# Attention plus mixture of experts on eight cores: seven silus by ScalarE, another order of SyncE, VectorE and GpSimd work up to step 16, maxima transposed through the up bank

**Profile.** One profiled execution on the slowest core, in us unless ns is written; L12 is line 12 of the kernel. 1 busy time (PEld: TensorE's weight loads), 2 busy tenths in 40 slices (PEclk: granted clock), 3 DMA queues, 4 the chain that ended last, 5 costly groups with the idle time before them and its releaser, 6 DMA issues.

```text
span 180.3 us, 3543 instructions; the slowest of 8 cores (171.4 to 180.3 us)
## 1 busy us (share of the span) xinstructions
PE 157.2 (87%) x970; PEld 92.7 (51%) x970; DVE 114.7 (64%) x261; ACT 84.8 (47%) x154; POOL 71.1 (39%) x80
## 2 busy tenths in 40 slices
PE   6679589969968899498879999999999999999982
PEld 5458358636534355143545655555554565555531
DVE  0558885539699488648447876696766679335412
ACT  3065837325654245136666535644344553546320
POOL 2232710046599990453154422522325222352200
PEclk9999955599999999969999999999999999999999
DMA  3899100000395669944404140340403244000001
GB/s 107 216 338 328 50 11 2 0 0 15 94 217 165 146 125 168 260 129 110 117 17 95 28 120 23 94 117 5 116 21 100 72 107 117 5 0 0 2 4 58
DMA packets 9223, 16.67 MB, mean 92 GB/s; under 512 B 1444, under 2 KB 2340, under 8 KB 9076
## 3 DMA queue, kind: packets, MB, share of 16 engines
q1 hardware_dynamic: 8772, 15.88, 34.2%
q10 hardware_dynamic: 432, 0.56, 1.0%
HBM read 14.63 MB, written 1.70 MB: 91 GB/s over the span
## 4 chain that ended last, share of the span: by engine, by line
PE 62%; DMA 7%; issue 7%; DVE 7%; SPq 5%; POOL 4%; ACT 4%; DVEq 0%; ACTq 0%; POOLq 0%
PE YB L627 12%; PE MB L566 8%; PE UB L437 6%; PE MSB L546 5%; DMA WB<-wide 5%; PE GB L437 4%; PE GB L438 4%; PE GB L439 3%; PE UB L438 3%; PE UB L439 3%; SPq L353 3%; DMA x_all<-x 3%; PE MB L576 2%; PE MSB L551 2%; PE MB L572 2%
## 5 line engine op out<-in xcount | busy, mean ns | idle before, releaser
L846 POOL TENSOR_TENSOR chain<-chain,WB 128x512 f32<-128x512 f32 x32 | 40.7, 1280 | 54.2 <-DVE chain L1022 47.1
L1016 DVE SCALAR_TENSOR_TENSOR chain<-chain,GB 128x512 f32<-128x512 f32 x34 | 23.3, 686 | 33.9 <-ACT chain L749 33.9
L987 DVE TENSOR_REDUCE MX<-MSB 128x4 f32<-128x1024 f32 x32 | 39.0, 1218 | 2.6 <-PE MSB L546 2.6
L736 ACT ACTIVATE PT<-MSB 128x1024 f32<-128x1024 f32 x32 | 32.6, 1019 | 16.7 <-PE MSB L551 11.1
L749 ACT ACTIVATE chain<-GB 128x512 f32<-128x512 f32 x34 | 20.3, 597 | 40.0 <-PE GB L439 39.9
L627 PE MATMUL YB<-chain,wd 128*128 128x512 f32 x68 | 34.5, 598 | 2.4 <-POOL chain L846 2.4
L437 PE MATMUL GB<-xs,wm 128*128 128x512 f32 x34 | 22.2, 652 | 3.7 <-DVE chain L1016 2.4
L1022 DVE SCALAR_TENSOR_TENSOR chain<-chain,UB 128x512 f32<-128x512 f32 x34 | 23.2, 682 | 2.1 <-PE UB L439 1.9
L546 PE MATMUL MSB<-K,Q 24*128 24x256 f32 x128 | 16.5, 333 | 1.7 <-DVE MX L987 1.2
L566 PE MATMUL MB<-PT,V 128*9 128x256 f32 x256 | 17.7, 395 | 0.0
L437 PE MATMUL UB<-xs,wm 128*128 128x512 f32 x34 | 17.3, 510 | 0.0
(11 more groups left out here) (136 smaller groups left out, 212.6 us busy)
## 6 DMA issues: line engine op xcount, KB each, us to landing
WB<-wide SPq DMA_DIRECT2D x32, 256.0 KB, 4.3
stage<-moe_w SPq DMA_DIRECT2D x2, 768.0 KB, 12.7
wd<-moe_w SPq DMA_DIRECT2D x1, 1088.0 KB, 13.0
spill<-qk SPq DMA_DIRECT2D x4, 256.0 KB, 4.7
K<-spill SPq DMA_DIRECT2D x12, 64.0 KB
Q<-spill SPq DMA_DIRECT2D x12, 64.0 KB
WB<-moe_w SPq DMA_DIRECT2D x1, 640.0 KB, 10.2
Q<-NM SPq DMA_DIRECT2D x32, 2.0 KB
```

The lines of the kernel that those rows point to most:

```text
L736: act.activation(PT[:, u % 2, hp, :], MSB[:, 2:4, :].rearrange("p e c -> p (e c)"), ACT.Exp, scale=1.0 / float(np.sqrt(np.float32(HD)))).t ...
L846: pool.tensor_tensor(chain[:, m % CHAIN, :], chain[:, m % CHAIN, :], WB[:, wide_slot(m), routed_rank[m] % 2, :], ALU.mult).then_inc(c_done, 1)
L987: v.tensor_reduce(place, MSB[:, 0:2, :].rearrange("p e (q c) -> p e q c", q=QB), AX.X, ALU.max).then_inc(mx_used, 1)
L1016: v.scalar_tensor_tensor(ch, ch, 1.0, GB[:, :], ALU.add, ALU.mult).then_inc(a_done, 1)
```

**Old kernel.**

- time, median of 3 (lowest to highest): 183.87 us (181.94 to 184.48)
- profiled execution: span of its slowest core, core 1: 180.3 us
- spans of the 8 cores in it: 171.4 to 180.3 us
- mean granted clock by core: 0.949 to 0.982
- PE / DVE / ACT / POOL busy, core 1: 87% / 64% / 47% / 39%

**Computes.**

```python
x = layernorm(x)                      # (32, 256, 128); xn below
q, k, v = rope(xn @ Wq.T + bq), rope(xn @ Wk.T + bk), xn @ Wv.T + bv      # 16 heads of 8
attn = softmax(q @ k.T / sqrt(8)) @ v @ Wo.T + bo
# 32 experts of 64, plus a shared expert of 128; 4 experts chosen per token from 2 of 4 groups
hidden = silu(xn @ gate_w.T) * (xn @ up_w.T)
moe = sum(weight * (hidden @ down_w.T)) + shared(xn)
out = x_in + attn + moe
```

**Patch.**

- The first seven units take silu in one ScalarE instruction; VectorE makes only the product with UB, and the next gate product waits for ScalarE alone.
- The Silu warm-up takes the place of the Tanh warm-up, between the two copies of x.
- The maxima are transposed into UB in place of MB, ahead of that step's up product; ScalarE negates them ahead of the unit's activation. The back transpose of the attention output is issued ahead of the up product.
- SyncE spreads routing weights ahead of the spill and of the restacking of the late K and Q, and the restacking goes out in four parts, one a step.
- The weights are split one step earlier; GpSimd does splits and rope ahead of the weighting; VectorE does the first product with UB ahead of the routing's top eight.

```diff
+SPILL, LOAD = (5, 8), (7, 11)
+SILUS = 7
-SPLIT_LEAD = 2
+SPLIT_LEAD = 3
...
-            def load_stack(n):
-                sp.wait_ge(spilled[n], 32)
+            def load_stack(n, h):
+                if h == 0:
+                    sp.wait_ge(spilled[n], 32)
...
-                sp.wait_ge(misc_used, misc["max", u] + 1)
+                sp.wait_ge(nm_done, u + 1)
...
-                for n in range(2):
-                    if s == 5 + 4 * n:
-                        spill_out(n)
-                    if s == 7 + 4 * n:
-                        load_stack(n)
                 done = sum(1 for m in range(MU) if 0 <= weigh_step[m] < s)
                 while spreads < NT * PAIRS // 2 and ...:
                     spread(spreads)
                     spreads += 1
+                for n in range(2):
+                    if s == SPILL[n]:
+                        spill_out(n)
+                    if LOAD[n] <= s < LOAD[n] + GH:
+                        load_stack(n, s - LOAD[n])
...
-            def turn_max(u):
+            def turn_max(u, m):
+                wait(pe, b_done, m)
                 pe.wait_ge(mx_used, 2 * (u + 1))
-                return pe.transpose(MB[:, 0:P], MX[:, u % 2, :], ident)
+                pe.transpose(UB[:, 0:P], MX[:, u % 2, :], ident).then_inc(mt_done, 1)
...
             def gate(m):
-                wait(pe, a_done, m)
+                if m <= SILUS:
+                    wait(pe, t_done, m)
+                else:
+                    pe.wait_ge(a_done, m - SILUS)
                 first(m, 0, GB, g_done)
             def up(m):
                 wait(pe, b_done, m)
+                wait(pe, nm_done, sum(len(turned_at(s)) for s in range(unit_step[m] + 1)))
                 first(m, 1, UB, u_done)
...
                 for use in uses_scored(s):
                     turn(use, values)
+                for use in uses_upped(s):
+                    turn(use, turn_out)
                 if m is not None:
                     up(m)
...
-                for use in uses_upped(s):
-                    turn(use, turn_out)
...
-                act.activation(chain[:, m % CHAIN, :], GB[:, :], ACT.Tanh, scale=0.5).then_inc(t_done, 1)
+                if m < SILUS:
+                    act.activation(chain[:, m % CHAIN, :], GB[:, :], ACT.Silu).then_inc(t_done, 1)
+                else:
+                    act.activation(chain[:, m % CHAIN, :], GB[:, :], ACT.Tanh, scale=0.5).then_inc(t_done, 1)
...
-            for i in range(NT):
-                keep_x(i)
+            keep_x(0)
+            act.activation(unused[:, 1:2], eps[:, :], ACT.Silu)
+            keep_x(1)
             for e in range(EARLY_SPLITS):
                 split_expert(e)
-            act.activation(unused[:, 1:2], eps[:, :], ACT.Tanh)
...
+                for n in turned_at(s):
+                    negate(n)
                 if m is not None:
                     tanh(m)
-                for _, n in uses_gated(s):
-                    negate(n)
...
             for s in STEPS:                        # GpSimd
-                for m in weighed_at(s):
-                    weighted(m)
+                if s == 0:
+                    weigh_chosen(0)
                 for e in split_at(s):
                     split_expert(e)
-                if s == 0:
-                    weigh_chosen(0)
...                                                # rope_late, rest_qk
+                for m in weighed_at(s):
+                    weighted(m)
...
             def times_up(m):
                 v.wait_ge(u_done, m + 1)
-                v.wait_ge(a_done, m + 1)
-                v.scalar_tensor_tensor(ch, ch, 0.5, UB[:, :], ALU.mult, ALU.mult).then_inc(b_done, 1)
+                if m < SILUS:
+                    v.wait_ge(t_done, m + 1)
+                    v.tensor_tensor(ch, ch, UB[:, :], ALU.mult).then_inc(b_done, 1)
+                else:
+                    v.wait_ge(a_done, m - SILUS + 1)
+                    v.scalar_tensor_tensor(ch, ch, 0.5, UB[:, :], ALU.mult, ALU.mult).then_inc(b_done, 1)
...
             open_route(0)
+            times_up(0)
             first_eight(0)
-            gated(0)
-            times_up(0)
             group_mask(0)
-            gated(1)
             times_up(1)
...
-                if s >= 0 and m is not None:
+                if m is not None and m >= SILUS:
                     gated(m)
```

More of the change, by code:

```diff
@@ L132, in program, with turned_at @@
     STEPS = range(-UNITS_AHEAD, max(WO_STEP[-1] + 2, down_step[-1] + 2))
-    def uses_gated(s):
-        return [("max", s // 2 - 1)] if s % 2 == 0 and 1 <= s // 2 <= AU else []
+    def turned_at(s):
+        return [s // 2 - 1] if s % 2 == 0 and 1 <= s // 2 <= AU else []
     def uses_scored(s):
@@ L156, in program @@
     for s in STEPS:
-        for use in uses_gated(s) + uses_scored(s) + uses_upped(s) + uses_last(s):
+        for use in uses_scored(s) + uses_upped(s) + uses_last(s):
             misc[use] = len(misc)
-    assert len(misc) == 3 * AU + 2 * B + NT + 1
+    assert len(misc) == 2 * AU + 2 * B + NT + 1
     unit_at = {s: m for m, s in enumerate(unit_step)}
+    units_before = lambda s: sum(1 for at in unit_step if at < s)
     weighed_at = lambda s: [m for m in range(MU) if weigh_step[m] == s]
@@ L291, in program @@
         rs_done = sem("rs_done")
+        mt_done = sem("mt_done")
+        nm_done = sem("nm_done")
         misc_done = sem("misc_done")
@@ L344, in spill_out @@
                     sp.dma_start(spill[n, t], raw(src[:, n, :])).then_inc(spilled[n], 16)
-            def load_stack(n):
-                sp.wait_ge(spilled[n], 32)
+            def load_stack(n, h):
+                if h == 0:
+                    sp.wait_ge(spilled[n], 32)
                 place = (K4, Q4)[n]
[L350 to L354, removed]
+                for t, part in enumerate(((0, 0, 1), (0, 1, 0))[n]):
+                    r = QUAD * h + HD * t
+                    sp.dma_start(raw(place[r:r + HD, :, T:2 * T]),
+                                 spill[n, part].rearrange("(g h d) c -> h d g c", g=GROUPS, h=GH)[h]).then_inc(stack_in[n], 16)
             def put_max(u):
                 b, g = divmod(u, GROUPS)
-                sp.wait_ge(misc_used, misc["max", u] + 1)
+                sp.wait_ge(nm_done, u + 1)
                 for q in range(QB):
@@ L646, in _ @@
                     gate(m)
-                for use in uses_gated(s):
-                    turn(use, turn_max)
+                for n in turned_at(s):
+                    turn_max(n, units_before(s))
                 p = s if 0 <= s < PSTEPS else None
@@ L668, in _ @@
                     turn(use, TURNS[use[0]])
-            pe.wait_ge(a_done, MU)
+            pe.wait_ge(a_done, MU - SILUS)
             turn_y(NT - 1, GB).then_inc(y_turned, 1)
@@ L725, in negate @@
                 wait(act, m_in[u % 2], 16 * QB * (u // 2))
-                read(("max", u), NM[:, u % 2, :], MB[0:QB * GH, 0:P], scale=-1.0)
+                act.wait_ge(mt_done, u + 1)
+                act.activation(NM[:, u % 2, :], UB[0:QB * GH, 0:P], ACT.Copy, scale=-1.0).then_inc(nm_done, 1)
             def exponentials(k):
@@ L984, in maxima @@
                 if hp == 0 and u >= 2:
-                    v.wait_ge(misc_done, misc["max", u - 2] + 1)
+                    v.wait_ge(mt_done, u - 1)
                 place = MX[:, u % 2, 0:QB * GH].rearrange("p (q h) -> p h q", q=QB)[:, 2 * hp:2 * hp + 2, :]
```

**Outcome.** Faster: a run takes 5.6% less time than it did.

| | before | after |
|---|---|---|
| time, median of 4 (lowest to highest) | 184.18 us (181.94 to 186.41) | 173.14 us (172.58 to 173.79) |
| ratio, 95% interval | | 0.944 [0.934, 0.954] |
| profiled execution: span of the slowest core | 180.3 us (core 1) | 172.0 us (core 2) |
| spans of the 8 cores | 171.4 to 180.3 us | 166.8 to 172.0 us |
| PE / DVE / ACT / POOL busy, that core | 157.2 / 114.7 / 84.8 / 71.1 us | 151.5 / 109.9 / 85.3 / 71.5 us |

What follows compares the result with a forecast made beforehand. TensorE was taken to bound the kernel from about 90 us, leaving gains between 15 and 90 us. Waits of 5.9 us, less 2.9 coming back, plus 1.0 for the table load, gave 4.0: 183.9 to 179.9 us, range 174.5 to 184.0.

Steps and rivals of the forecast that it cites:

- SyncE's order, priced by one core's wait: Between 15 and 90 us on core 1: spreads issued first remove TensorE's 2.4 us wait for a weighted product.
- The silu frees GB before VectorE's routing work: Between 15 and 90 us: GB is free once ScalarE has read it, so TensorE's 2.4 us wait goes.
- The new place of the first table load: Load moves from the Q and K rounding path into ScalarE's wait for x: up to 1.3 us, 1 counted.
- The clock: Core 1, 25 to 40 us, granted 0.63: some 4 us more if the fall goes on slow cores; not summed.
- Half of the sum, 2.9 us, comes back: Later waits end last, and maxima in UB put the up product behind VectorE and ScalarE: 2.9 us lost.
- From 90 us on nothing changes: From about 90 us TensorE, busy 28.6 of 30 us, bounds the kernel; no product goes, so the length stays.
- The way to the other side: Router's tanh needs another table: four more 1.28 us loads early, plus UB waits, give 186 us; slower by over 2%: 0.10.

**Why the prediction was wrong.**

**The outcome and its main cause.** The kernel became 11.0 us faster, from 184.2 to 173.1 us, ratio 0.944 [0.934, 0.954]. No single edit carries it. The largest part is SyncE's order, which puts the spreading of the routing weights ahead of the restacking transfers: with the old order alone put back the kernel took 177.7 us on the mean in place of 173.2, 4.5 us more. By ratios to the kernel before on the same chip, 0.982 in place of 0.944, it is some 7 us of 184. With the maxima back in the bank MB it took 175.7 us, with the silus alone undone 174.4, with GpSimd's old order 173.9. SyncE's order and the maxima stand clear of the changed kernel's 172.6 to 173.8 us; the silus (173.5 to 175.4) do not. The mean of the eight cores' spans, which scatters less, gives 2.8, 2.3, 2.0 and 1.0 us for the four, 8.1 together, where the whole change took 6.7 us against the kernel before on one chip and 9.0 on the other. On the slowest core alone SyncE's order stands out as it does; over all cores the parts are more alike. The kernels did not all run on one chip, so a difference of a microsecond between them is not shown.

**Direction, right; size, too small.** The prediction was 179.9 us, 4.0 us less, with a range down to 174.5. The measured 173.1 lies below it. Two terms of the sum were too small, and one thing counted as a cost was a gain.

**SyncE's order, priced by one core's wait: the term that failed most.** The prediction gave the spread weights 2.4 us, TensorE's wait on core 1, and then halved it. The order is worth 4.5 us on the slowest core. With only it put back TensorE waited 3.1 to 7.4 us for weighted products over the eight cores, where in the changed kernel it is 1.4 to 2.3 and before it was 0 to 3.3 us. So the old order costs more in the faster kernel than it did in the old one. The same is seen in the kernel before with only TensorE's earlier waits filled by products of zeros: the first exponential came 3.2 us earlier on the mean, and this wait grew from 1.2 to 2.8 us on the mean and was 6.5 us on the slowest core. What is won ahead of it is in part lost there: 1.2 of the 3.2 us were left at the seventh exponential, and the time was that of the kernel before (180.8 and 180.9 us). With the silus alone 2.4 of 3.2 us were left at the seventh, and the time was 3.4 us less, 177.5 us.

**The silu frees GB before VectorE's routing work, so TensorE's wait at 19 to 23 us goes: right.** That wait was 1.9 us at its longest and is 0.6 us now. The new place of the first table load, worth 1 us in the sum, was not tried by itself, so no run shows that term.

**The clock: a term left at nothing.** The prediction named about 4 us, should the fall of the clock at 20 to 40 us go too, and put none of it into the sum. It went on every core. In the profiles of the two kernels in which TensorE waits idle for GB, 13 of 16 cores were granted less than full clock between 20 and 32 us, down to 0.50, which is 1.2 of 2.4 GHz; in the six where that wait is short or filled, 48 of 48 were at 1.00. That the idle wait causes the fall was shown by leaving it as long as it was and only filling it with products of zeros: the clock stayed at 1.00 on all 8 cores, and the first exponential came at 46.8 us in place of 50.0. That agrees with the Trainium skill, "TensorE: Matmul & The Clock Gate", section "Part 1: The HAM clock gate", by which the throttled state is the default and activity releases it. At the end it is worth less than the 4 us named: with the silus alone undone, so that the wait and the fall are both back, the kernel took 174.4 in place of 173.2 us, 1.3 us more by the unrounded times, 2.0 by the mean of the cores' spans, and 3.7 by the ratios, 0.964 and 0.944. Only two executions stand behind that kernel's figures. It belonged into the sum all the same, as the change itself removes its condition.

**Half of the sum, 2.9 us, comes back, some of it at UB: right that something does, wrong on UB.** On the slowest core TensorE waits 2.4 us in all for UB on account of the maxima, 0.8 us at most at a time. But the way through UB is a gain as the kernel now stands, with the output's back transpose ahead of the up product: with the maxima back in MB it took 2.5 us more. What came back stands elsewhere: on four cores TensorE now waits about 2 us for the small DMA with the row of maxima near 72 us and is granted 0.50 for some us behind it, and these cores take 16.7 to 17.1 us from the seventh to the eleventh exponential, the other four 13.1 to 13.2; before it was 12.3 us on the mean.

**From 90 us on nothing changes: nearly right.** The last 21 exponentials take 77.5 us, 1.0 less. But it holds only because the maxima went to UB: with the output's back transpose ahead of the up product and the maxima in MB, the same stage took 81.0 us.

**A row not used.** VectorE waited 4.1 us before the change for the routing's weights, whose three GpSimd instructions stood behind a split. The new order removed that, and the first exponential came 1.5 us earlier for it; at the end little was left, 173.9 against 173.2 us, as the wait for the maxima took it back.

**The way to the other side** was that the router's tanh might need another table than Silu. It did not: after the change there are three table loads in all, each 1.28 us, one more than before, and none stands between the silus. By the Trainium skill, "ScalarE: Activation LUTs", section "Table sets: the hidden batching unit", tables are loaded as sets of functions; the trace agrees, as tanh ran under the set loaded for Silu.

What stays open: why the wait for the row of maxima falls on four of the eight cores and not on the others was not tried, nor SyncE's order alone on the kernel before. The two kernels with the idle wait do not show why three of their sixteen cores kept full clock.

**What to carry to other kernels.**

Where a short wait of TensorE is followed by a stretch at half clock, count the wait and the stretch as one cost, and try it by filling the wait: if the clock holds, removing the wait gives both. A transfer issued late on a busy queue has no fixed price: time won ahead of it can make the wait for it longer, here from 1.2 to 2.8 us on the mean for 3.2 us won, so price it at the new pace and not by the old wait. Where a change has many parts, look for what each can lose to the next limit; here the GpSimd order won 2.9 us up to the seventh exponential and next to nothing at the end (0.8 us, within the scatter). Where the metric is the slowest of many cores, read a part's worth from the mean of the cores too, which scatters less.

**What the runs showed of the hardware.**

Issuing a DMA held SyncE for about 0.47 us for each restacking transfer (12 in 5.69 us) and 0.61 us for each spread (2 in 1.22 us). With twelve in a row ahead of the spread, GpSimd waited 6.9 us for its weights.

A single idle wait of 1.9 us was followed by a fall of TensorE's granted clock to 0.50: with the silus undone it is the only one near 20 us, and six of eight cores fell. In the kernel before a wait of 0.9 us stands ahead of it, with 0.9 us of products between them, and seven of eight fell. The 0.9 us alone, in the kernel before with the silus alone, let none of eight fall there. The fall lasts differently: three of the seven cores of the kernel before are back at 1.00 by 28 us, the other four not before 34. One core of that kernel had the same two waits as the others, about 2 us later than core 1, and was granted 1.00 from 18 to 40 us. Why it escaped was not tried.
